# A graph layer and a gated feed-forward layer on one core: three chunks of x ahead of the weights, and chunks in packets of 7 KB

### What does this kernel compute?

```python
# x (12500, 256); src, dst, edge_weight (212500,)
def _L0_gnn_ref(x, edge_src, edge_dst, edge_weight, eps, w1, b1, w2, b2):
    msgs = edge_weight[:, None] * x[edge_src]
    agg = jax.ops.segment_sum(msgs, edge_dst, num_segments=N)
    h = (1.0 + eps[0]) * x + agg
    h = jax.nn.relu(h @ w1 + b1)
    return h @ w2 + b2
...
x = x + _L0_gnn_ref(_layernorm(x, axis=-1), src, dst, edge_weight, ...)
x = x + _L0_ffn_ref(_layernorm(x, axis=-1)[None], ...)[0]   # shared MLP + top 2 of 4 experts
```

### What does the change do?

Two things. First, the rows of a chunk are laid out another way: before, row r*128 + p of a chunk went to partition p (7 separate rows of 1 KB for each partition, each a packet); after, partition p holds rows 7p to 7p + 6, which are 7 KB in one piece in DRAM. Loads from x and stores to xn both use it, so every row of xn stays where it was. Second, SyncE issues the load of chunk 3 after those of chunks 1 and 2 and ahead of the nine pieces of the weights, where it was issued after them; chunk 4 stays behind the weights.

```diff
         def chunk_of(a, c):
-            return a.rearrange("(c r p) d -> p c r d", p=P, r=R)[:, c]
+            return a.rearrange("(c p r) d -> p c r d", p=P, r=R)[:, c]
...
             for n in range(4):
                 sp.dma_start(wts[:, part(T * KT, n, 4)], weight[:, part(T * KT, n, 4)]).then_inc(wts_landed, 16)
-            load_chunk(sp, 1)
-            load_chunk(sp, 2)
+            for c in range(1, 4):
+                load_chunk(sp, c)
             for n in range(9):
                 sp.dma_start(wpk[:, part(WCOLS, n, 9)], packed[:, part(WCOLS, n, 9)]).then_inc(weights_landed, 16)
-            for c in range(3, RING):
+            for c in range(4, RING):
                 load_chunk(sp, c)
```

### What does the profiler show before the change?

How to read it: one execution, slowest core, us unless ns; L and a number is a source line. 1 busy time by engine, 2 the same in 40 slices (tenths; PEclk the granted TensorE clock), 3 DMA queues, 4 the chain that set the end, 5 groups by cost and what they waited for, 6 DMA issues and landing times.

```text
span 2165.1 us, 47922 instructions
## 1 busy us (share of the span) xinstructions
PE 1870.2 (86%) x13411; PEld 1733.5 (80%) x13411; DVE 1294.8 (60%) x5987; ACT 532.5 (25%) x1818; POOL 1575.3 (73%) x1671
## 2 busy tenths in 40 slices
PE   2777899988898888989888988889988889898898
PEld 2766888888888888888788888888888888887787
DVE  6887566665556555655555555655556555555554
ACT  3344422222222212222222222221222222221213
POOL 7755777777777777777777777777777777777772
PEclk9876999999898998998998889998899989899989
DMA  9864444444444444444444444444444444444441
GB/s 345 271 204 120 121 127 126 120 127 124 121 127 120 126 119 127 120 126 119 127 124 122 124 122 126 119 127 119 127 119 126 125 121 126 119 127 119 126 120 52
DMA packets 150516, 287.42 MB, mean 133 GB/s; under 512 B 32048, under 2 KB 97200, under 8 KB 150480
## 3 DMA queue, kind: packets, MB, share of 16 engines
q0 software_dynamic: 79728, 217.82, 34.8%
q1 hardware_dynamic: 49776, 48.09, 6.9%
q10 hardware_dynamic: 20976, 21.10, 3.1%
HBM read 261.20 MB, written 25.69 MB: 133 GB/s over the span
## 4 chain that ended last, share of the span: by engine, by line
POOL 48%; PE 23%; issue 19%; DVE 4%; DMA 3%; ACT 2%; POOLq 1%; SPq 1%; ACTq 0%; DVEq 0%
POOL rows L282 48%; PE p_agg L599 10%; PE p_C L730 3%; DMA rows<-xn,idx 2%; PE p_A L876 2%; PE p_B L724 2%; DVE bst L362 1%; PE p_A L873 1%; PE p_A L871 1%; PE p_D L849 1%; DMA agg<-in_x 1%; ACT agg L480 1%; DVE sel L582 1%; PE p_B L721 1%; PE p_F L647 1%
## 5 line engine op out<-in xcount | busy, mean ns | idle before, releaser
L282 POOL DMA_INDIRECT rows<-xn,idx x1525 | 1443.8, 947 | 472.0 <-issue 449.6
L599 PEld LDWEIGHTS p_agg<-sel,rows 128*128 128x128 f32 x6644 | 854.2, 209 | 264.8 <-issue 194.2
L599 PE MATMUL p_agg<-sel,rows 128*128 128x64 f32 x6644 | 873.3, 293 | 204.5 <-DMA rows<-xn,idx 108.2
L582 DVE TENSOR_SCALAR sel<-iota_f,relc,wc 128x64 f32<-128x64 f32 x1502 | 365.7, 340 | 42.6 <-DVE grank L807 24.9
L750 ACT ACTIVATE s1T<-p_B,wpk 128x128 f32<-128x128 f32 x196 | 61.4, 364 | 652.9 <-PE p_B L724 652.9
L730 PE MATMUL p_C<-xn2T,wpk 128*128 128x128 f32 x1568 | 211.2, 293 | 0.0
L730 PEld LDWEIGHTS p_C<-xn2T,wpk 128*128 128x128 f32 x1568 | 203.8, 210 | 0.0
L282 POOL DMA_INDIRECT rows<-in_x,src_i x119 | 113.1, 950 | 59.0 <-issue 33.4
L757 ACT ACTIVATE e1T<-p_C,wpk 128x128 f32<-128x128 f32 x392 | 112.0, 368 | 132.4 <-PE p_C L730 132.4
L724 PE MATMUL p_B<-xn2T,wpk 128*128 128x128 f32 x784 | 124.3, 307 | 0.0
L876 PE MATMUL p_A<-wpk,h2T 128*128 128x256 f32 x392 | 121.7, 441 | 0.0
(11 more groups left out here) (112 smaller groups left out, 2204.1 us busy)
## 6 DMA issues: line engine op xcount, KB each, us to landing
rows<-xn,idx POOLq DMA_INDIRECT x1525
xn<-agg ACTq DMA_DIRECT2D x14, 896.0 KB, 5.4
xnt<-xn SPq DMA_DIRECT2D x98, 128.0 KB
xt<-in_x SPq DMA_DIRECT2D x98, 128.0 KB
out<-y SPq DMA_DIRECT2D x98, 128.0 KB
agg<-in_x ACTq DMA_DIRECT2D x9, 896.0 KB, 8.6
agg<-in_x SPq DMA_DIRECT2D x5, 896.0 KB, 15.0
rows<-in_x,src_i POOLq DMA_INDIRECT x119
```

The costliest lines, as they stand in the source:

```text
L282: nc.gpsimd.indirect_dma_start(rows[:, st.par, k, :], None, table, bass.IndirectOffsetOnAxis(at, 0)).then_inc(rows_landed[b], 16)
L582: last = nc.vector.tensor_scalar(sel[:, g, n, :], iota_f[:], edge_node_of(st, g, k), edge_weight_of(st, g, k), ALU.is_equal, ALU.mult)
L599: last = nc.tensor.matmul(bank_[:, c * WIN:(c + 1) * WIN], rows[:, st.par, K0[g] + k, c * P:(c + 1) * P], sel[:, g, k, :], start=(k == 0), ...
```

### What were the times without the change?

| | |
|---|---|
| median of 3 runs | 2170.88 us (2170.73 to 2178.2) |
| time of the profiled execution | 2166.89 us |
| span of its profile | 2165.1 us |
| GpSimd (POOL) busy | 1575.3 us, 73% |
| TensorE (PE) busy | 1870.2 us, 86% |
| VectorE (DVE) busy | 1294.8 us, 60% |
| ScalarE (ACT) busy | 532.5 us, 25% |
| granted TensorE clock | 0.898 of full speed |

### What happened to the run time?

Run time stayed within half a per cent, down by 0.35%.

| | before | after |
|---|---|---|
| median of 20 runs each | 2172.24 us | 2166.38 us |
| ratio, 95% interval | | 0.9965 [0.9954, 0.9976] |
| time of the profiled execution | 2166.89 us | 2154.66 us |
| span of its profile | 2165.1 us | 2152.9 us |
| granted TensorE clock in it | 0.898 | 0.901 |

The kernel is faster by 0.35% of its time (0.24% to 0.46%), some 6 to 8 us. In a later series of 12 executions of the changed kernel (experiment 4) one was in a slow state, at 5806.33 us, and is left out of the ratio; the other eleven took 2156 to 2165 us.

What follows compares the result with a forecast made beforehand. The prediction took GpSimd, issuing one gather every 1.25 us, to bound the kernel after the head; 2170.9 - 7 (order) - 1 (shorter issues, last store) + 1 (chunks 4 and 5 wanted earlier) = 2163.9 us, between 2155 and 2172 us.

Steps and rivals of the forecast that it cites:

- The path: Where x is normalised: bringing GpSimd's next gather (188.37 us) forward was to bring the end forward by about as much.
- The step that failed: At VectorE's wait for chunk 3: issued ahead of the weights, the whole 6.97 us goes, and about 7 us reaches GpSimd.
- The term of 1 us taken back: At the loads of chunks 4 and 5: wanted 7 us earlier while the queues are full, they cost 1 us.
- The step that the packets give little: On the DMA engines, first 150 us: bound by bytes at 47 to 50 us per MB, so 7 KB packets give little.
- The term of 1 us for shorter issues and the last store: At the DMA issues and the last store: shorter with the change, a gain of 1 us.
- The rival: In the head: 7 KB packets delay 1 KB-row gathers, 2 us for each of some eight groups, 16 us; slower, chance 0.10.

Runs made afterwards that it cites:

- experiment 4: The changed kernel run again, with nothing further changed, for a second trace: 2161.42 us against 2167.57 us for the kernel before, ratio 0.9972 [0.9959, 0.9985].

### Why the prediction held in its sum and was wrong about which half pays

**The path.** The prediction said that GpSimd's gathers bound the kernel once x is normalised, and that the end moves with the release, the moment at which all chunks are stored and the gathers from xn may start. That held. The release moved from 188.37 to 180.16 us, and behind it GpSimd again issued a gather every 1.25 us. With chunk 3 issued last on purpose (VectorE waited 13.67 us for it) the release was at 198.50 us and the kernel took 12.6 us more than the changed one. In the eight traces of this case, with releases between 180.16 and 198.50 us, the end came 1972.7 to 1978.7 us behind the release; these 6 us are as large as the gain, so the span of a single trace can't show a gain of this size.

**The size.** The time forecast was 2163.9 us, 7 us or 0.32% below the kernel before. Measured were 2166.38 us against 2172.24 us, 0.35% (0.24% to 0.46%). That the sum came out is partly luck: its 7 us were put down to the order alone, which alone brought nothing, and the packets, which it gave almost nothing, were what let them through.

**The step that failed: that the order alone would bring the 7 us.** It brought none: with chunk 3 ahead of the weights and packets of 1 KB the kernel was at 0.9998 [0.9985, 1.0010] of the time before. The wait of 6.97 us did go, and 7.1 us of it reached the scaling of chunk 2. But ScalarE then came to its own stores and loads 7 us sooner, at 37.88 us, when the last piece that SyncE had issued was still to land (at 45.5 us; in the kernel before it landed at 44.8 us, just ahead of ScalarE's first of these issues at 45.02 us). Its three next issues took 6.4 us instead of 1.5. While it issued, ScalarE neither scaled a chunk nor gave VectorE the next inverse, so VectorE waited 7.4 us for it instead of 2.7.

**The term of 1 us taken back because chunks 4 and 5 are wanted sooner while the queues are full** named the right place and missed the size and the kind. With the order alone it was 4.9 us at once and the whole lead by the last chunk, and it wasn't a wait for data but time in which the issuing engine was held. In the changed kernel it was nothing in one trace and 1.5 us in the other. With packets of 1 KB and the new order, but with SyncE issuing the two loads in question and the same bytes moved, ScalarE's issues were short and the gain was there: 0.9967 [0.9953, 0.9981]. With the source indices moved out of that stretch instead it was there too, though one of the three issues still took 2.92 us: 0.9968 [0.9956, 0.9979].

**The step that the packets give little, as the engines are bound by bytes,** was wrong in the trace. The queue of ScalarE's loads and stores took 50.3 us of one engine per MB in packets of 1 KB and 42.7 in packets of 7 KB, 15% less. With the packets alone the wait for chunk 3 fell from 6.97 to 2.99 us, chunk 0 came 1.03 us sooner and the gathers were released at 183.15 us; the time was at 0.9990 [0.9978, 1.0002], so of the time alone "little" is not refuted. I had read 47, 49 and 50 us per MB of three queues as one number, though they differ in what they move as well as in their packets; nearly equal costs in one kernel don't show what another packet size would cost. The Trainium skill, DMA: Bandwidth & Descriptors, section Specifications, names 512 B as the least transfer for line rate; here 1 KB packets still cost 18% more per byte than 7 KB, so this trace doesn't bear out that nothing is to be won above that size.

**The term of 1 us for shorter issues and the last store** came out in size and in another place. Of the 8.21 us by which the release moved, 6.97 are the wait for chunk 3 and 0.89 come from chunk 0, on which VectorE started at 6.32 instead of 7.21 us; that leaves 0.35 us for what the term had named.

**The main cause, then:** the change gains because chunk 3 arrives before VectorE asks for it (about 7 us), of which the packets alone give 4 and the order the last 3; and the gain survives because with packets of 7 KB the first issues of ScalarE in that stretch took 0.34 to 0.48 us in both traces, where with 1 KB packets and the new order they took up to 3.02 us. Measured in time, the order without the packets gives 0%, the packets without the order 0.1% (between 0.22% and nothing), and together they give 0.35% and, in a second series, 0.28%.

**The rival, that 7 KB packets would hold up the gathers,** didn't come. The gathers cost 48.6 us of one engine per MB before and 47.3 after, and GpSimd waited 17.0 us for buffers in the first 180 us, against 25.6 before.

**Why the profile shows 12.2 us and the medians 6.** 8.2 us lie ahead of the release. The other 4 come at the 18th gather behind it, for which GpSimd waited 4.23 us in the kernel before and not at all in the changed one:

```profile
213.54 0.94 POOL L282 DMA_INDIRECT rows<-xn,idx  x1 [4.23 <-DVE idx L533]
```

```profile
201.42 0.94 POOL L282 DMA_INDIRECT rows<-xn,idx  x1 [0.30 <-issue]
```

A second trace of the changed kernel lacked this wait too (0.49 us), but had its release at 182.99 us and a span of 2159.5 us, so only 5.6 of the 12.2 us were found again. Set beside the medians, some 5 to 7 us of the 12.2 belong to this one execution and not to the change. The granted clock between 180 and 220 us was 0.68 before and 0.87 and 0.88 in the two traces after, so it doesn't tell these two apart. What makes two executions of one kernel differ wasn't tried.

**What stays open:** what it is that holds an issue. How busy the DMA engines are doesn't decide it alone: their share was 1.07 between 36 and 50 us in the kernel with the order alone, where ScalarE's issues were held, and 1.07 between 37 and 45 us where SyncE issued the two loads, and there each took 0.38 us (the next two small loads of SyncE together 3.31 us instead of 0.82). Nor do source pieces that are still to land: in the changed kernel the last of them landed at 42.7 us, and ScalarE's loads at 37.59 and 42.05 us took 0.45 and 0.44 us to issue. In the changed kernel nine weight pieces still took 11.97 us to issue, and one load of 7 KB packets took 1.97 us in one of two traces.

### What carries over to other kernels?

Look at the length of the DMA issues themselves on every engine that also computes. When a change brings such an engine to its issues sooner, ask whether earlier transfers are still under way then, for a held issue is lost compute time there; to let another engine issue them can be enough. In a timeline that merges several issues into one row, look at each by itself before you call it held, for a wait between them counts into the row. Fewer, larger packets shortened the transfer and the issue here, and two halves of a change can give little or nothing alone and something together, so time each half before you name the cause.

### What did the runs show of the hardware?

- The issue of one load of 896 KB from ScalarE took 0.58 us in packets of 1 KB in most places, and 1.77 to 3.02 us where it came soon behind other transfers in the kernels with the new order; in packets of 7 KB it took 0.44 to 0.57 us, and 1.97 us once. From SyncE two such loads of 1 KB packets took 0.38 us each at the same point of the kernel. The Trainium skill, DMA: Bandwidth & Descriptors, section Issuing engines are not separate DMA queues, says that spreading transfers over several issuing engines saves only the sequencer's time to start them, usually small beside the transfer. The traces agree with the first part (the bytes moved between 20 and 57 us were 14.18 and 14.26 MB when two loads changed engine), and here the second part didn't hold: with that time saved the kernel was at 0.9967 of the time before, without it at 0.9998.
- The DMA engines took 15% less time per byte with 7 KB packets (42.7 against 50.3 us of one engine per MB; 42.3 with the packets alone, 49.4 with the order alone).
- 24 matmuls of the aggregation took 5.22 us at 124.71 us and 2.79 us at 186.16 us in the kernel with the order, 1 KB packets and late source indices. The granted clock was 0.50, the lower of the two levels (1.2 GHz), at the first and 1.00 at the second. It had fallen to 0.50 by 111 us, after TensorE had been busy for 2.1 of the 4 us between 106 and 110 us, and was still 0.50 at 132 us. But 24 such matmuls took 5.22 us at 91.18 us too, where the clock is shown as 1.00, so the granted clock alone doesn't give their time.
